# Sorted experts: base rows through slots, results scattered to the output, one load of owners, fewer meetings between stages

### Which function is being tuned?

```python
x = hidden_states.reshape(-1, h)                 # layer-normed, 1024 x 128
logits = x @ gate_w                              # 8 experts
top_val = jnp.max(logits, axis=-1, keepdims=True)
top_id = jnp.argmax(logits, axis=-1)
score = jax.nn.sigmoid(top_val)
xs = x * score
...                                              # y[e] = (silu(xs @ rt_gate[e]) * (xs @ rt_up[e])) @ rt_down[e]
routed = jnp.einsum('eth,te->th', y, onehot)     # the chosen expert alone
shared = _swiglu(x, sh_gate, sh_up, sh_down)
return (shared + routed).reshape(b, s, h)        # and x = x + this
```

### What was edited?

In the last stage: (1) the logits are taken from the centred rows, not from the normed ones, and the inverse deviation is multiplied into the score and into a row factor; (2) ScalarE makes the token rows tile by tile; (3) the base rows are copied from PSUM and scattered into slots of a second DRAM tensor, which is filled with blanks in the stage ahead, and are loaded back in two parts; (4) the slot's result has its base added and is scattered straight to the output, with empty rows skipped by a bound, so that no result is loaded back; (5) the owners are read in one load; (6) the results go round three PSUM banks and the first group has three slots; the first six slots get their base in one addition. Across stages: the semaphores of a stage are cleared by GpSimd at the end of the following one, without the extra meeting of all engines. The delta rule computes the keys' part ahead of the queries', and warming matmuls (products of the identity that nobody reads) are moved, added and taken out. GpSimd's lists are moved behind the other engines' lists in three blocks, otherwise unchanged.

```diff
@@ end_stage
-        self.nc.clear_and_free_semaphores([self.semaphores.pop(name) for name in own])
-        self.nc.all_engine_barrier()
+        assert not self.finished
+        self.finished = [self.semaphores.pop(name) for name in own]
+
+    def clear_finished(self):
+
+        self.nc.clear_and_free_semaphores(self.finished)
+        self.finished = []
@@ first cross attention, tensor
-                project_out(BATCH - 1, range(PAIRS - 2, PAIRS))
-                keep_warm(s, 6, 0)
+                project_out(BATCH - 1, range(PAIRS - 2, PAIRS - 1))
+                keep_warm(s, 12, 0)
+                project_out(BATCH - 1, range(PAIRS - 1, PAIRS))
+                keep_warm(s, 3, 0)
@@ ternary feed-forward, tensor
+                        if b == 1 and j == J - 1:
+                            keep_warm(s, 5, 2)
...
-                keep_warm(s, 10, 2)
+                keep_warm(s, 4, 2)
@@ delta rule, scalar
+                half_tanh(0, 1)
+                for b in range(BATCH):
+                    act.wait_ge(sem("dr_projected"), 6 + b + 1)
+                    a(root_beta[:, b, :], bank[:, 6 + b, :], ACT.Tanh, scale=0.5).then_inc(sem("beta_tanh"), 1)
+                square(0, 1)
+                half_tanh(1, 0)
...
+                square(1, 0)
+                root_lengths(0)
...
+                widen_lengths(0)
+                root_lengths(1)
+                widen_lengths(1)
@@ delta rule, vector
+                dve.wait_ge(sem("last_tap"), 2)
+                add_tap(0, 0).then_inc(sem("query_tap"), 1)
+                silu(0, 1)
+                dve.wait_ge(sem("query_tap"), 1)
+                step(add_tap(0, 1))
+                add_tap(0, 2).then_inc(sem("dr_mixed"), 1)
+                silu(1, 0)
+                silu(2, 2)
@@ second cross attention, sync
                 sp.dma_start(s.sorted_rows[:, :].rearrange("(n p) r -> p n r", p=P), s.blank[:, :, :]
                              ).then_inc(sem("blank_stored"), 16)
+                sp.dma_start(s.sorted_base[:, :].rearrange("(n p) d -> p n d", p=P), s.blank[:, :, 0:P]
+                             ).then_inc(sem("empty_stored"), 16)
@@ experts, sync
-                sp.wait_ge(sem("routed_scattered"), 16 * SLOTS)
-                for b in range(BATCH):
-                    sp.dma_start(returned[:, 4 * b:4 * b + 4, :], s.token_out[b * SEQ:(b + 1) * SEQ, :].rearrange(
-                        "(n p) d -> p n d", p=P)).then_inc(sem(f"returned_{b}"), 16)
...
+                sp.wait_ge(sem("base_scattered"), 16 * TILES)
+                for h, tiles in enumerate((slice(0, EARLY), slice(EARLY, SLOTS))):
+                    sp.dma_start(slot_base[:, tiles, :], s.sorted_base[tiles.start * P:tiles.stop * P, :].rearrange(
+                        "(n p) d -> p n d", p=P)).then_inc(sem(f"slot_base_loaded_{h}"), 16)
+                sp.wait_ge(sem("stored"), 16 * SLOTS)
@@ experts, gpsimd
                 for t in range(TILES):
-                    pool.wait_ge(sem("slots_ready"), 1)
-                    pool.wait_ge(sem("token_rows_ready"), t // 4 + 1)
...
+                    pool.wait_ge(sem("token_rows_ready"), t + 1)
+                    g.indirect_dma_start(s.sorted_rows[:, :], slots_of(t), token_rows[:, t, :], None
+                                         ).then_inc(sem("rows_scattered"), 16)
+                for n, b in enumerate(BATCHES):
+                    pool.wait_ge(sem("base_rows_ready"), n + 1)
+                    for t in range(4 * b, 4 * b + 4):
+                        g.indirect_dma_start(s.sorted_base[:, :], slots_of(t), base_rows[:, t, :], None
+                                             ).then_inc(sem("base_scattered"), 16)
                 for n in range(SLOTS):
-                    pool.wait_ge(sem(f"slot_rows_loaded_{n // 4}"), 16)
                     pool.wait_ge(sem("slot_out_ready"), n + 1)
-                    g.indirect_dma_start(s.token_out[:, :], bass.IndirectOffsetOnAxis(token_ids(slot_rows, n), 0),
-                                         slot_out[:, n, :], None).then_inc(sem("routed_scattered"), 16)
+                    g.indirect_dma_start(out.rearrange("b t d -> (b t) d"), token_ids(n), slot_out[:, n, :], None,
+                                         bounds_check=TOK - 1, oob_is_err=False).then_inc(sem("stored"), 16)
@@ experts, scalar
+                act.wait_ge(sem("factor_ready"), 1)
+                for t in range(TILES):
+                    act.wait_ge(sem("tokens_turned"), t // 4 + 1)
+                    a(token_rows[:, t, 0:P], bank[:, 4 + t // 4, (t % 4) * P:(t % 4 + 1) * P], ACT.Copy,
+                      scale=factor[:, t, :]).then_inc(sem("token_rows_ready"), 1)
@@ experts, vector
+                    if n < EARLY:
+                        v.tensor_copy(slot_out[:, n, :], result(n)).then_inc(sem("result_taken"), 1)
+                    else:
+                        v.tensor_tensor(slot_out[:, n, :], result(n), slot_base[:, n, :], ALU.add
+                                        ).then_inc(sem("slot_out_ready"), 1)
+
+                def early_bases():
+                    dve.wait_ge(sem("result_taken"), EARLY)
+                    dve.wait_ge(sem("slot_base_loaded_0"), 16)
+                    v.tensor_tensor(slot_out[:, 0:EARLY, :], slot_out[:, 0:EARLY, :], slot_base[:, 0:EARLY, :], ALU.add
+                                    ).then_inc(sem("slot_out_ready"), EARLY)
+                    dve.wait_ge(sem("slot_base_loaded_1"), 16)
...
-                dve.wait_ge(sem("base_ready"), 1)
-                for b in range(BATCH):
-                    dve.wait_ge(sem(f"returned_{b}"), 16)
...
@@ experts, tensor
                 pe.wait_ge(sem("moe_gate_loaded"), 16)
...
+                        ins = mm(bank[:, 6, n * EXPERTS:(n + 1) * EXPERTS],
+                                 s.centered[:, b, q * P:(q + 1) * P], gate_w[:, :], start=True, stop=True)
...
+                def load_owners():
+                    kept = [pe.alloc_register(f"owner_{n}") for n in range(SLOTS)]
+                    pe.wait_ge(sem("owners_ready"), 1)
+                    pe.load(kept, owner_index[0:1, 0:SLOTS])
+                    return [pe.snap(register, min_val=0, max_val=EXPERTS - 1) for register in kept]
...
-                pe.wait_ge(sem("owners_ready"), 1)
-                owners = [pe.value_load(owner_index[0:1, n:n + 1], min_val=0, max_val=EXPERTS - 1)
-                          for n in range(SLOTS)]
+                for n in range(I + 1):
+                    shared_unit(n)
+                pe.wait_ge(sem("shared_ready"), I)
+                base(BATCHES[0])
+                shared_unit(I + 1)
+                owners = load_owners()
+                pe.wait_ge(sem("shared_ready"), 2 * I)
+                base(BATCHES[1])
+                keep_warm(s, 8, 7)
```

More of the change, by code:

```diff
@@ L42, in __init__ @@
     def __init__(self, nc, ctx):
-        self.nc, self.ctx, self.semaphores = nc, ctx, {}
+        self.nc, self.ctx, self.semaphores, self.finished = nc, ctx, {}, []
         self.ln_count = self.uncentered = self.xn_count = 0
@@ L1377, in _ @@
                     ins.then_inc(sem("down_projected"), 1)
-                keep_warm(s, 10, 2)
+                keep_warm(s, 4, 2)
+            @block.gpsimd
+            def _(pool):
+                nc.gpsimd.memset(share[:, :], 1.0 / WEIGHTS).then_inc(sem("ffn_constants"), 1)
+                nc.gpsimd.memset(hidden[:, :, :, 0:1], 0.0).then_inc(sem("ffn_constants"), 1)
+                nc.gpsimd.memset(hidden[:, :, :, SEQ + 1:SEQ + 2], 0.0).then_inc(sem("ffn_constants"), 1)
+                s.clear_finished()
 def stage_delta_rule(s, i):
@@ L1856, in _ @@
                                  start=True, stop=True)
+                        if tile % 4 == 3 and tile < TILES - 1:
+                            keep_warm(s, 1, 0)
                     ins.then_inc(sem("lengths_summed"), 1)
@@ L1985, in _, with then @@
                 keep_warm(s, 5, 6)
+            @block.gpsimd
+            def _(pool):
+                g = nc.gpsimd
+                n = 0
+                def then(ins):
+                    nonlocal n
+                    n += 1
+                    ins.then_inc(sem("dr_constants"), 1)
+                    pool.wait_ge(sem("dr_constants"), n)
+                then(g.memset(half[:, :], 0.5))
+                then(g.memset(padded[:, :, :, 0:TAPS - 1], 0.0))
+                then(g.memset(values[:, :, :, 1:2], 0.0))
+                then(g.memset(S[:, 0, :, 0, :], 0.0))
+                then(g.memset(spread[:, :, :, :], 0.0))
+                then(g.affine_select(out=spread[:, :, :, :], in_=spread[:, :, :, :], compare_op=ALU.not_equal,
+                                     fill=1.0, base=0, pattern=[[-1, DH], [-DH, HEADS], [0, DH]],
+                                     channel_multiplier=1))
+                then(g.tensor_copy(spread_r[:, :, :, :], spread[:, :, :, :]))
+                then(g.memset(blocks[:, :, :, :], 1.0))
```

(144 more changed lines are left out.)

222 lines of the change are left out of this document (91 added, 131 removed).

### Where does the old version spend its time?

How to read it: one execution, slowest core, us unless ns; L and a number is a source line. 1 busy time by engine, 2 the same in 40 slices (tenths; PEclk the granted TensorE clock), 3 DMA queues, 4 the chain that set the end, 5 groups by cost and what they waited for, 6 DMA issues and landing times. The chain is left out here.

```text
span 672.8 us, 9237 instructions
## 1 busy us (share of the span) xinstructions
PE 588.7 (88%) x3358; PEld 325.7 (48%) x3358; DVE 422.0 (63%) x824; ACT 276.9 (41%) x473; POOL 306.2 (46%) x277
## 2 busy tenths in 40 slices
PE   5867989999998999999969759988999988987592
PEld 3644534444434344444326325565677666565251
DVE  6953655777655457777249873679999954435152
ACT  4112455455553355555323705664444311531241
POOL 5400208888882078888800004002999930014052
PEclk8897899999999999999969988889999997978696
DMA  8100000000000000000000000000000000801212
GB/s 208 24 1 1 1 0 1 1 1 1 1 0 1 0 1 2 1 1 1 1 0 1 0 0 1 0 1 0 1 0 2 0 2 3 253 25 42 61 37 86
DMA packets 18226, 12.85 MB, mean 19 GB/s; under 512 B 4555, under 2 KB 16789, under 8 KB 18181
## 3 DMA queue, kind: packets, MB, share of 16 engines
q1 hardware_dynamic: 15829, 9.99, 5.4%
q0 software_dynamic: 1120, 1.74, 0.8%
q10 hardware_dynamic: 1232, 0.53, 0.3%
HBM read 9.05 MB, written 3.20 MB: 18 GB/s over the span
## 5 line engine op out<-in xcount | busy, mean ns | idle before, releaser
L752 DVE TENSOR_REDUCE peaks<-bank 128x2 f32<-128x1024 f32 (+1 forms) x80 | 91.3, 1141 | 62.2 <-PE bank L883 49.7
L669 ACT ACTIVATE probs<-bank 128x1024 f32<-128x1024 f32 (+1 forms) x80 | 78.4, 1022 | 59.0 <-PE bank L923 48.8
L941 PE MATMUL bank<-probs,values 128*64 128x512 f32 (+1 forms) x320 | 78.8, 607 | 0.0
L598 POOL TENSOR_TENSOR prob_sums<-prob_sums,probs 128x1024 f32<-128x1024 f32 x32 | 75.7, 2365 | 6.5 <-ACT probs L669 5.0
L1509 POOL TENSOR_TENSOR dr_asked<-dr_state,queries 128x512 f32<-128x512 f32 x32 | 48.9, 1529 | 54.2 <-ACT dr_state L1615 53.9
L772 DVE RECIPROCAL sum_inverse<-squared 128x256 f32<-128x256 f32 x32 | 55.0, 1735 | 21.5 <-ACT squared L681 21.5
L595 POOL TENSOR_TENSOR prob_sums<-probs 128x1024 f32<-128x1024 f32 x16 | 38.0, 2378 | 58.9 <-ACT probs L669 58.9
L1615 ACT ACTIVATE dr_state<-bank 128x256 f32<-128x256 f32 x64 | 24.5, 383 | 47.7 <-DVE dr_padded L1732 39.7
L1898 PE MATMUL bank<-dr_xn,identity 128*128 128x256 f32 x128 | 41.3, 404 | 0.8 <-DVE dr_xn L1745 0.6
L1895 PE MATMUL bank<-dr_state,identity 128*128 128x256 f32 x128 | 39.0, 386 | 1.9 <-DVE queries L1715 1.0
L603 POOL TENSOR_TENSOR prob_sums<-prob_sums,probs 77x1024 f32<-77x1024 f32 x16 | 37.9, 2367 | 0.3
(11 more groups left out here) (436 smaller groups left out, 1175.4 us busy)
## 6 DMA issues: line engine op xcount, KB each, us to landing
sorted_rows<-blank_rows SPq DMA_DIRECT2D x1, 1080.0 KB, 13.5
x_wkv<-in_L_xattn_Wkv SPq DMA_DIRECT2D x2, 512.0 KB, 6.5
rt_in<-in_L_ffn_rt_gate SPq DMA_DIRECT2D x1, 1024.0 KB, 6.1
rt_in<-in_L_ffn_rt_up SPq DMA_DIRECT2D x1, 1024.0 KB, 8.6
slot_rows<-sorted_rows SPq DMA_DIRECT2D x3, 288.0 KB, 3.9
x_rows<-in_x ACTq DMA_DIRECT2D x1, 512.0 KB, 4.1
x_wq<-in_L_xattn_Wq SPq DMA_DIRECT2D x1, 512.0 KB, 4.0
x_wo<-in_L_xattn_Wo SPq DMA_DIRECT2D x1, 512.0 KB, 9.0
```

Of the source, the lines that this page charges most:

```text
L598: s.pool(nc.gpsimd.tensor_tensor(total, total, probs[:, side, kt, :, :], ALU.add))
L669: a(probs[0:w, n % 2, kt, :, :], bank[0:w, at:at + 2, :], ACT.Exp).then_inc(sem("probs_ready"), 1)
L752: v.tensor_reduce(target, source, AX.X, ALU.max).then_inc(sem("max_taken"), 1)
L941: ins = mm(bank[at, OUT, :], values[0:w, kt, j * P + hh * DH0:j * P + (hh + 1) * DH0], probs[0:w, n % 2, kt, hh, :], start=kt == 0, stop=k ...
```

### How long did it take before?

| | us |
|---|---|
| median of 3 runs (670.03 to 678.5) | 675.79 |
| profiled execution: its time | 674.54 |
| profiled execution: span | 672.8 |
| TensorE busy | 588.7 |
| VectorE busy | 422.0 |
| GpSimd busy | 306.2 |
| ScalarE busy | 276.9 |
| last stage, from its first instruction to the end of the span | 588.9 to 672.8 |

### Faster or slower?

Change in run time: -4.4%.

The changed kernel takes 644.41 us (median of 4 runs, 642.91 to 646.46) against 674.22 us of the kernel before on the same chip (4 runs, 670.03 to 678.5): ratio 0.956, 95% interval 0.949 to 0.963. The profiled executions have spans of 672.8 and 642.4 us, 30.4 us apart. The starts of the stages (first instruction of each in the timelines) divide the difference of the spans; the last stage is cut once more at its first matmul with routed weights and at the end of its last result.

What follows compares the result with a forecast made beforehand. The prediction took the last stage's one dependent chain as the bound: 9 + 4 + 6 - 3 - 2 = 14 us there, plus 6.5 and 2 elsewhere, sum 22.5, so 675.79 becomes about 653 us, range 643 to 663.

Steps and rivals of the forecast that it cites:

- logits from the centred rows: the first scatter leaves about 9 us earlier: Last stage, start: logits no longer wait for the finished layer norm, only the cheap factor waits for the deviation; 9 us gained.
- one load of the owners less eight warming matmuls: 4 us: Last stage, before TensorE uses landed rows: one load removes most of 5.62 us, warming matmuls give some back; 4 us gained.
- the end: 6 us less, 3 charged for the bunched scatters: Last stage's end: reload, last addition and final store go, 6 us less; base scatters bunch six result scatters, 3 us charged.
- the second blank store delays the gate's weights: 2 us: Ahead of the last stage's logits: second blank store doubles one taking 13.5 us and may hold back gate weights; 2 us charged.
- borders and key order 6.5, extra clock 2: Earlier stages: 2 us at each late border, 1 at the first, 1.5 for key order; extra warming matmuls' clock 2 more.
- The strongest way to the other side: Last stage: about 30 us of added work not hidden, against some 27.5 us removed, giving 678 us; held unlikely.

### Why was the prediction right in its main point and short in its sum?

Forecast were 653 us, 643 to 663, and faster by over 2% with 0.91. Measured were 644.41 us, ratio 0.956 (0.949 to 0.963). The direction and the range held, the range only just: the traces show 30.4 us of gain, the forecast summed 22.5. Part of the agreement is luck: ahead of the first slot 9 + 4 us were forecast and 13.4 came, but of these the centred rows are worth 2.0 and the owners' load 7.2.

**The main cause.** The last stage is one dependent chain and lost 17.8 of the 30.4 us (83.9 to 66.15). That this is its own doing is shown: with the last stage as before and all else changed the kernel took 660.55 us, ratio 0.9749 (0.9681 to 0.9817), and that stage 84.3 us. Of the 17.8 us, 13.4 lie ahead of the first slot, which starts 29.0 instead of 42.4 us after the stage's start, and the largest single part of them is the owners' load: reading the fifteen owners one by one again made the stage 7.2 us longer, while taking the logits from the normed rows again made it 2.0 us longer. The remaining 4 us or so were not taken apart by a run. The other 12.6 us lie in the stages ahead.

**Step "logits from the centred rows: the first scatter leaves about 9 us earlier": size near, cause wrong.** It left 8.3 us earlier. With the logits put back behind the finished norm it left only 3.3 us later, and the stage took 2.0 us more. By the traces the larger part, 5.0 us, is mostly centring that no longer waits for GpSimd's constants (1.65 us) and norm matmuls that took 1.95 and 2.05 us there instead of 3.28 and 3.29.

**Step "one load of the owners less eight warming matmuls: 4 us": under-sized.** With fifteen loads put back TensorE idles 5.8 us ahead of the second base, the matmuls behind it run at half speed, and the stage grows by 7.2 us. The term was read as the idle time behind the landed rows (5.62 us); the loads as a whole took the 8.0 us from 621.45, where the base's matmuls ended, to 629.45, and in the new order they would stand ahead of the base too. The warming matmuls cost 1.7 us, and the rows landed only about when they ended.

**Step "the end: 6 us less, 3 charged for the bunched scatters": the 6 was right, the charge was too low, the net is nothing.** From the last result to the end it takes 10.43 us against 10.34. Reload, addition and store went, and a backlog of GpSimd took their place: fifteen scatters at 1.29 us, the first only at 620.51. Without the base's way through the slots (no base scatters, no base added) that stretch was 4.48 us, 5.9 below the kernel before, the last scatter issued 1.2 instead of 6.6 us after the last result, and the stage took 5.7 us less, 60.4. The backlog is not the eight base scatters: GpSimd ended them at 608.26 and idled 12.26 us, the bases of the first six slots were loaded at about 612.9, and what held the results back is the one addition for six slots, which waits for the sixth result at 618.65.

**Step "the second blank store delays the gate's weights: 2 us": did not happen.** The weights landed 2.55 us after their issue and TensorE stood 0.16 us for them.

**Left out: the slots' own pace.** Fifteen slots took 26.7 instead of 31.2 us, at a granted clock of 1.00 instead of 0.94, with three banks for the results instead of one. Both can be seen at work: the first four matmuls with routed weights took 3.51 us before and 1.98 after, and ahead of the slots' last products TensorE stood 2.3 us in all before, 1.6 of them until VectorE had emptied the one bank, and 1.1 after, none of it for a bank. No run took the banks apart from the clock. Only the six slots ahead of the first result scatter can have moved the end; behind it GpSimd set the pace.

**Step "borders and key order 6.5, extra clock 2": 12.6 came.** The borders between the stages, forecast at 5, gave 6.7: from VectorE's last result to the next stage's first instruction it takes 1.25, 3.07 and 3.65 us before and 0.30, 0.50 and 0.49 after. Of this 2.9 us are the meetings' own gaps, as they came back with the meetings; the rest goes with the warming matmuls that stood ahead of them. The key order, the keys' part computed ahead of the queries', was forecast at 1.5 and gave 3.3, with the warming matmuls of that stage (its old form put back: delta rule 165.5 instead of 162.2). What is left, 2.6 us, is for the clock and all else, against the 2 forecast. Putting the meetings back made the kernel 652.69 us, ratio 0.9651 (0.959 to 0.9713), with 8.6 us more in the delta rule, at a granted clock of 0.64 to 0.69 in stretches where the changed kernel has 0.77 to 1.00. How much of that belongs to the meetings stays open: it is one profile, the timed intervals overlap, and with the old form of that stage the meetings went with only 2.2 us (167.8 and 165.5). The first cross attention's 1.9 us are less than that stage varies from trace to trace.

**The strongest way to the other side (the added stores, scatters and loads aren't hidden, 678 us)** did not come: of some 30 us of added work 5.7 showed. The stores ran beside the second cross attention (17.6 us in both kernels), the scatters beside the first slots.

### What carries over to other kernels?

Scalar reads in an engine's list are serial work of that engine: read them in one load, and put it where the engine waits anyhow. When results leave by indirect DMA, the issuing engine's pace (here 1.29 us each) is a resource of its own: a condition that holds back the first of them moves the whole train, so release them one by one as they become ready. No run here tried that. A change that reorders many things should be judged part by part: here the part with the best story, the centred rows, brought 2 us, and the plain one, the single load, 7.

### What did the runs show of the hardware?

- An indirect scatter of 128 rows of 512 bytes keeps GpSimd for 0.98 us, the next follows at 1.29 us, and it lands 2.2 us (median) after its issue. The Trainium skill, "Perfetto Trace Analysis", section "DMA Instruction — SWDGE (GPSIMD)", says that the profiled end of such an instruction is the end of writing descriptors and not of the transfer; the trace agrees, as the landing comes later than the 0.98 us. The Trainium skill, "DMA: Bandwidth & Descriptors", section "Anatomy of one DMA — SWDGE (gpsimd) path", fits one transfer on this path by about 2.0 us plus bytes over 436e3 per us; for 64 KB that is an estimate of 2.15 us, near the 2.2.
- Empty rows, skipped by the bound, did not make the scatter visibly cheaper to issue: 0.98 us against 0.96 when every row was written.
- Fifteen scalars read one by one from SBUF held TensorE for 8.0 us, about 0.53 us each; one load of all fifteen left 0.04 us to wait.
- With the meetings put back the first 9 us of the delta rule ran at a granted clock of 0.64 (1.00 is full speed, 2.4 GHz), with TensorE busy 8.96 of them. The kernel before, with meetings too, had 0.81, and the traces without them 0.81 or 1.00, so the border's gap alone does not tell the clock behind it. After the 5.8 us of idle time for the fifteen loads, four matmuls took 0.85 instead of 0.45 us, the step between 1.2 and 2.4 GHz. The Trainium skill, "TensorE: Matmul & The Clock Gate", Part 1, says that the throttled clock is the default and that activity releases it; that agrees with the slow matmuls behind this idle stretch.
- The same code, the first cross attention, took 299.7 to 304.8 us from trace to trace, at a granted clock of 0.93 to 0.98 in its first 150 us. That is more than two of the six experiments changed in their own stage (2.0 and 3.3 us).
